# Storing the last half of y on two engines and passing it on tile by tile through its layer norm, gate and output projection

## The diff under test

The last stage's store is divided: ScalarE stores tiles 0 and 1, VectorE stores tile 2. TensorE sums the mean of the first half tile by tile, each matmul waiting for its own tile, and puts the mean into banks 3 and 4 (it used 0 and 1, which hold the scan's sums). In place of three scalings followed by three gatings, VectorE scales tile 0, and then alternates: scale the next tile, gate the one before it. Each gated tile has its own signal, and the output projection waits for each tile. The variance, the subtraction of the mean and the rest of the layer are as they were.

```diff
+STORES = KH * DT - 1
...
+        LAST_MEAN = [3, 4]
...
-                    norm_sums(e + 1, y, DT, 128, mean384,
-                              lambda j: pe.wait_ge(y_evac, ONE + (it + 1) * (KH * DT)))
+                    for j in range(NH):
+                        for t in range(DT):
+                            if j == 0 and t < DT - 1:
+                                pe.wait_ge(y_evac, ONE + it * STORES + (KH - 1) * DT + t + 1)
+                            elif j == 0:
+                                pe.wait_ge(y_last, it + 1)
+                            mm = pe.matmul(ps[:, LAST_MEAN[j], :], mean384, y[:, t, j * HALF:(j + 1) * HALF],
+                                           start=t == 0, stop=t == DT - 1)
+                        mm.then_inc(ln_mean, 1)
+                    square_sums(e + 1, DT, 128, mean384)
...
-                            pe.wait_ge(ln_out, 2 * (e + 1) + j + 1)
-                            project(g, CP, lambda t: out_w[:, t, m * CP:(m + 1) * CP],
-                                    lambda t: y[:, t, j * HALF:(j + 1) * HALF], DT)
+                            for t in range(DT):
+                                if t < DT - 1:
+                                    pe.wait_ge(y_out, it * (NH * (DT - 1)) + j * (DT - 1) + t + 1)
+                                else:
+                                    pe.wait_ge(ln_out, 2 * (e + 1) + j + 1)
+                                mm = pe.matmul(ps[0:CP, A0 + g % RING, :], out_w[:, t, m * CP:(m + 1) * CP],
+                                               y[:, t, j * HALF:(j + 1) * HALF], start=t == 0, stop=t == DT - 1)
+                            mm.then_inc(proj_done, 1)
...
-                        for d in range(DT):
+                        for d in range(DT if kh + 1 < KH else DT - 1):
...
-                    if gate is not None:
-                        for t in range(tiles):
-                            i = dve.scalar_tensor_tensor(out=dst[0:p, t, cols], in0=dst[0:p, t, cols], scalar=gain[0:p, t:t + 1],
-                                                         in1=rstd[0:p, cols], op0=ALU.mult, op1=ALU.mult)
-                        i.then_inc(ln_scaled, 1)
-                        dve.wait_ge(ln_scaled, 2 * e + j + 1)
-                        for t in range(tiles):
-                            i = dve.scalar_tensor_tensor(out=dst[0:p, t, cols], in0=dst[0:p, t, cols], scalar=shift[0:p, t:t + 1],
-                                                         in1=gate[0:p, t, cols], op0=ALU.add, op1=ALU.mult)
-                        i.then_inc(ln_out, 1)
-                        continue
...
+            def normalise_y(e, it, gain, shift):
+
+                for j in range(NH):
+                    cols = slice(j * HALF, (j + 1) * HALF)
+                    dve.wait_ge(ln_mean, 2 * e + j + 1)
+                    dve.tensor_tensor(y[:, :, cols], y[:, :, cols], spread(ps[:, LAST_MEAN[j], :], DT), ALU.subtract).then_inc(ln_cen, 1)
+                for j in range(NH):
+                    cols = slice(j * HALF, (j + 1) * HALF)
+
+                    def scale(t):
+                        dve.scalar_tensor_tensor(out=y[:, t, cols], in0=y[:, t, cols], scalar=gain[:, t:t + 1],
+                                                 in1=rstd[:, cols], op0=ALU.mult, op1=ALU.mult)\
+                            .then_inc(y_scaled if t < DT - 1 else ln_scaled, 1)
+
+                    def gated(t):
+                        if t < DT - 1:
+                            dve.wait_ge(y_scaled, (it * NH + j) * (DT - 1) + t + 1)
+                        else:
+                            dve.wait_ge(ln_scaled, 2 * e + j + 1)
+                        dve.scalar_tensor_tensor(out=y[:, t, cols], in0=y[:, t, cols], scalar=shift[:, t:t + 1],
+                                                 in1=z[:, t, cols], op0=ALU.add, op1=ALU.mult)\
+                            .then_inc(y_out if t < DT - 1 else ln_out, 1)
+
+                    dve.wait_ge(ln_rstd, 2 * e + j + 1)
+                    dve.wait_ge(ln_cen, 2 * e + 2)
+                    scale(0)
+                    for t in range(1, DT):
+                        scale(t)
+                        gated(t - 1)
+                    gated(DT - 1)
...
-                    normalise(e + 1, y, y, DT, 128, seg(wout, SEG_OUT, "ong"), seg(wout, SEG_OUT, "onb"), gate=z)
+                    j = stage(KH - 1)[1]
+                    dve.wait_ge(acc_done, FREE_H + (it + 1) * (BODIES_L * BODY))
+                    dve.tensor_scalar(walk(y[:, DT - 1, :], stage(KH - 1)[2], j),
+                                      ps[:, Y0 + DT - 1, :].rearrange("p (a c) -> p a c", a=HR), 1.0, None, ALU.mult)\
+                        .then_inc(y_last, 1)
+                    normalise_y(e + 1, it, seg(wout, SEG_OUT, "ong"), seg(wout, SEG_OUT, "onb"))
```

More of the change, by code:

```diff
@@ L216, in build_program @@
         exp_done, mult_done, scan_done, hc_done, acc_done = sem("exp_done"), sem("mult_done"), sem("scan_done"), sem("hc_done"), sem("acc_done")
-        y_evac, carry_saved = sem("y_evac"), sem("carry_saved")
+        y_evac, y_last, carry_saved = sem("y_evac"), sem("y_last"), sem("carry_saved")
+        y_scaled, y_out = sem("y_scaled"), sem("y_out")
         u_ready, u_abs, u_exp, u_w1, u_ln = sem("u_ready"), sem("u_abs"), sem("u_exp"), sem("u_w1"), sem("u_ln")
@@ L243, in _ @@
                     sp.dma_start(win[:, :], w_in[bass.ds(l, 1)].rearrange("l p w -> (l p) w")).then_inc(win_loaded, 16)
-                    sp.wait_ge(y_evac, ONE + it * (KH * DT))
+                    sp.wait_ge(y_evac, ONE + it * STORES)
                     sp.sem_inc(space_seen, 1)
@@ L280, in _ @@
                                     sp.dma_start(crep[:, m, :], row(N + n)).then_inc(c_copied[m], 16)
-                sp.wait_ge(y_evac, ONE + (b + 1) * (depth * KH * DT))
+                sp.wait_ge(y_evac, ONE + (b + 1) * (depth * STORES))
                 sp.dma_start(wtail[:, 0:W_TAIL], w_tail).then_inc(tail_loaded, 16)
@@ L302, in norm_sums, with square_sums @@
                     mm.then_inc(ln_mean, 1)
+                square_sums(e, tiles, p, mean)
+            def square_sums(e, tiles, p, mean):
                 for j in range(NH):
@@ L432, in scan_body @@
                         if first:
-                            pe.wait_ge(y_evac, ONE + it * (KH * DT) + kh * DT)
+                            pe.wait_ge(y_evac, ONE + it * STORES + kh * DT)
                         accumulate(gb, 0, start=first)
@@ L774, in spread, with normalise @@
                 return v.unsqueeze(1).to_broadcast([v.shape[0], tiles, HALF])
-            def normalise(e, src, dst, tiles, p, gain, shift, gate=None):
+            def normalise(e, src, dst, tiles, p, gain, shift):
                 for j in range(NH):
```

## What the kernel has to compute

```python
def vss_block(x, p):
    xn = layer_norm(x, n1g, n1b)
    xv, z = jnp.split(xn @ in_w, 2, axis=-1)
    z = jax.nn.silu(z)
    ...
    ys = ssm_scan(xs, delta, A, Bs, Cs) + Ds[None, :, :, None] * xs
    y0 = ys[:, 0] + ys[:, 2, :, ::-1]
    y1 = ys[:, 1] + ys[:, 3, :, ::-1]
    y1 = jnp.transpose(y1.reshape(b, DI, w, h), (0, 1, 3, 2)).reshape(b, DI, L)
    y = jnp.transpose((y0 + y1).reshape(b, DI, h, w), (0, 2, 3, 1))
    y = layer_norm(y, ong, onb) * z
    x = x + y @ out_w
    h2 = jax.nn.gelu(layer_norm(x, n2g, n2b) @ w1 + b1, approximate=False)
    return x + (h2 @ w2 + b2)
...
for i in range(DEPTH):
    x = vss_block(x, tuple((a[i] for a in params)))
```

## Baseline

| | |
|---|---|
| the three runs, median | 27973.67 us |
| the profiled execution | 27973.9 us |
| its span | 27972.1 us |
| granted TensorE clock, mean | 0.943 |
| PE busy | 24576.2 us (88%) |
| DVE busy | 22303.0 us (80%) |
| ACT busy | 20887.2 us (75%) |
| POOL busy | 19258.6 us (69%) |

### One profiled run, no edit

The page is one execution under the profiler, slowest core; times in us unless marked ns, Lnnn a source line. Parts: engine busy times, 40 slices in busy tenths (PEclk is TensorE's granted clock), DMA queues, the critical chain, the costliest instruction groups (busy, mean ns, idle before and its releaser), DMA issues.

```text
span 27972.1 us, 396828 instructions
## 1 busy us (share of the span) xinstructions
PE 24576.2 (88%) x84024; PEld 12405.3 (44%) x84024; DVE 22303.0 (80%) x19728; ACT 20887.2 (75%) x36656; POOL 19258.6 (69%) x9940
## 2 busy tenths in 40 slices
PE   8888888888888888888888888888888888888888
PEld 4444444444444444444444444444444444444444
DVE  8877777777887777777788777777778777777777
ACT  8777777777777777777777777777777777777777
POOL 7766666666766666666676666666677666666666
PEclk9999999999999999999999999999999999999999
DMA  2222222221222222222122222222212222222222
GB/s 76 65 64 65 65 65 65 65 65 61 75 66 65 65 65 65 65 65 65 60 76 66 64 65 65 65 65 65 65 61 76 66 65 65 65 65 65 65 65 61
DMA packets 938690, 1836.37 MB, mean 66 GB/s; under 512 B 105616, under 2 KB 105744, under 8 KB 931088
## 3 DMA queue, kind: packets, MB, share of 16 engines
q1 hardware_dynamic: 936464, 1811.33, 21.1%
HBM read 1788.89 MB, written 22.02 MB: 65 GB/s over the span
## 4 chain that ended last, share of the span: by engine, by line
PE 36%; DVE 21%; issue 18%; ACT 16%; POOL 7%; DVEq 2%; ACTq 1%; POOLq 0%; DMA 0%; SPq 0%
PE ps L401 16%; DVE hb L888 11%; PE ps L316 8%; PE ps L394 6%; POOL hb L1069 5%; ACT scaled L653 4%; DVE y L830 4%; DVE hb L868 3%; ACT a_side L682 3%; ACT ps L682 2%; ACT y L628 2%; PE ps L357 1%; PE ps L306 1%; PE ps L348 1%; PE ps L300 1%
## 5 line engine op out<-in xcount | busy, mean ns | idle before, releaser
L1069 POOL TENSOR_TENSOR hb<-hb,crep 128x1536 f32<-128x1536 f32 x4608 | 15894.4, 3454 | 1476.6 <-DVE hb L888 1281.4
L401 PE MATMUL ps<-hb,cst 128*128 128x512 f32 x27648 | 13387.3, 622 | 1535.8 <-POOL hb L1069 908.0
L401 PEld LDWEIGHTS ps<-hb,cst 128*128 128x128 f32 x27648 | 5098.6, 198 | 6792.0 <-issue 5496.5
L653 ACT ACTIVATE scaled<-xnr,bt 128x384 f32<-128x384 f32 x11520 | 6723.4, 603 | 0.0
L682 ACT ACTIVATE a_side<-work,a_neg 128x512 f32<-128x512 f32 x8640 | 6104.2, 713 | 339.9 <-DVE hb L888 329.1
L888 DVE TENSOR_TENSOR_SCAN hb<-a_side,carry,ps 128x512 f32<-128x512 f32 x4320 | 5232.9, 1261 | 862.3 <-PE ps L394 853.9
L888 DVE TENSOR_TENSOR_SCAN hb<-a_side,ps 128x512 f32<-128x512 f32 x4320 | 4980.7, 1203 | 1136.0 <-PE ps L394 1042.4
L394 PE MATMUL ps<-cst,scaled 128*128 128x128 f32 x34560 | 4741.9, 279 | 583.4 <-DVE hb L888 487.7
L1065 POOL COPY carry<-hb 128x3 f32 x2304 | 434.2, 188 | 6828.0 <-DVE hb L888 6827.8
L394 PEld LDWEIGHTS ps<-cst,scaled 128*128 128x128 f32 x34560 | 3951.2, 142 | 2444.9 <-issue 1139.6
L682 ACT ACTIVATE ps<-work,a_neg 128x512 f32<-128x512 f32 x5184 | 3519.2, 679 | 1498.0 <-DVE hb L888 1440.2
(11 more groups left out here) (118 smaller groups left out, 18571.9 us busy)
## 6 DMA issues: line engine op xcount, KB each, us to landing
crep<-rows_bc SPq DMA_DIRECT2D x4608, 256.0 KB, 3.1
brep<-rows_bc SPq DMA_DIRECT2D x1728, 256.0 KB, 3.3
wout<-w_out SPq DMA_DIRECT2D x36, 1641.0 KB, 7.1
wscan<-w_scan SPq DMA_DIRECT2D x36, 870.0 KB, 4.5
win<-w_in SPq DMA_DIRECT2D x36, 785.0 KB, 4.6
rows_bc<-xd SPq DMA_DIRECT2D x144, 128.0 KB, 2.0
x<-x_in SPq DMA_DIRECT2D x4, 768.0 KB, 5.9
out<-x SPq DMA_DIRECT2D x4, 768.0 KB, 4.4
```

The costliest lines, as they stand in the source:

```text
L401: mm = pe.matmul(ps[:, Y0 + d, :], ident, hb[:, m, d, :], start=start, stop=stop)
L653: nc.scalar.activation(scaled[:, u % SCALED, c, :], du_turned(kh)[:, c, :], ACT.Copy, scale=bt[:, bass.ds(((k * NH + j) * TC + c) * N + i ...
L1069: pool.tensor_tensor(hb[:, nn, :, :], hb[:, nn, :, :], spread_c(crep, nn), ALU.mult)\
```

## Expected

The unoverlapped chain of engines handing on y after the scan was taken to bound each layer: gains of 2.55 and 2.9 us less 0.45 make 5.0 us, 180 us in all, giving 27,794 us, range 27,730 to 27,875.

## On the chip

Faster: a run takes 0.76% less time than it did.

| | before | after |
|---|---|---|
| median of the runs, 6 of each | 27972.21 us | 27758.07 us |
| lowest to highest | 27960.78 to 27983.85 us | 27729.15 to 27766.03 us |
| span of the profiled execution | 27972.1 us | 27751.6 us |
| granted TensorE clock, mean | 0.943 | 0.947 |

The ratio is 0.9924, with a 95% interval of 0.9913 to 0.9935: the change takes 214 us off, 5.9 us a layer.

The account below looks back on a forecast made before the run.

Parts of the forecast that it names:

- Where it acts: After the scan in each layer: nothing overlaps while engines hand y on, so every microsecond of the chain counts, 36 times.
- Store and mean: From first tile stored to first mean: 5.3 us before, 2.75 us after with matmuls starting per tile; gain 2.55 us a layer.
- the 0.74 us put down to the clock: In the mean of y before: its 12 passes take 5.98 us a layer, 0.74 us above full clock.
- Gate and projection: From start of scaling to projection's end: 15.85 us before, 12.9 us after with tile-by-tile gating; gain 2.9 us a layer.
- The allowance of 0.45 us a layer: At the projection: 0.45 us taken off the gain for layers where the shorter idle does not keep the clock up.
- the sum for the edited legs: Store, mean, gate and projection together: 5.0 us a layer, 180 us in all.
- The way to the other side: Small pieces hold the clock at half through mean, variance and projection: 9.3 us a layer, 28,310 us; slower given 0.03.

## Review

### Why the prediction held, and what it had wrong

The time fell from 27972.21 to 27758.07 us (ratio 0.9924, interval 0.9913 to 0.9935), and a fall to 27,794 us had been forecast. The main cause: at the end of each of the 36 layers, where nothing else overlaps, TensorE now begins on the first stored or gated tile, so it idles 1.2 us and 1.1 us where it idled 2.8 us and 3.1 us. That pays twice.

- Overlap. From the first store of y to the first subtraction of its mean, and from the first scaling to the first subtraction from the new x, a layer took 5.72 and 16.54 us in the kernel before once added matmuls of constants held the clock up, and 4.09 and 14.89 us with the change. The overlap is worth 1.63 and 1.65 us, 118 us in all.
- Clock. In the kernel before as it is, these two legs averaged 6.20 and 17.59 us. The remaining 0.48 and 1.05 us, and 0.75 us in the norm of x and the MLP behind them, belong to a clock that stood at half and now does so less often: 82 us. Of these, the 27 us in the norm and the MLP are read from one execution of each kernel. That adding matmuls alone to the kernel before takes off 83 us (27888.69 us, ratio 0.9972) shows that the clock has such a price without any overlap.

These two make 200 us of the 218 us by which the legs of the two traces differ; the other 18 us lie in the scan's part of the layer and are not attributed.

Point by point:

- Where it acts. That every microsecond of this chain counts, 36 times, held: in the trace the edited legs lost 2.11 + 2.70 = 4.81 us a layer, 173 us, and the span lost that and more (220.5 us).
- Store and mean, forecast 2.55 us, measured 2.11. The kernel before was forecast well (0.83 us to the first stored tile and 5.32 us from there, 6.15 us in all, measured 6.20), the kernel after came 0.5 us later than forecast (0.83 and 2.75 us, 3.58 in all, measured 4.09). About half of this is the stores. The forecast read the first tile as stored 0.83 us after the first store began, which is when the second store begins; the first store takes 1.02 us, and 1.14 us with VectorE's beside it, and VectorE took 1.12 us for its tile, not 0.7. TensorE started 1.19 us after the stores' start. The other half is the six passes: counted as 2.62 us by the distance of their starts, they take 2.87 to 2.90 us until the next engine's step. In the forecast for the kernel before, this 0.25 us was part of the 0.74 us put down to the clock and taken to vanish; the clock's share was 0.48 us. The third tile was never what the mean waited for. With ScalarE storing all three tiles the kernel took 27753.19 us and this leg 4.01 us, so VectorE's half of the store is worth nothing.
- Gate and projection, forecast 2.9 us, measured 2.70. The mechanism held: TensorE started 2.2 us after the start of scaling in place of 4.3, and the second half ran unbroken. The end came 13.1 us after the start of scaling and not 12.9: the start was 0.1 us later, and the last pass takes longer than 0.44 us.
- The allowance of 0.45 us a layer for a clock that still falls was not needed. Half clock, a granted clock of 0.5, stood in 9 layers in the mean and in 21 layers in the projection before, in none after. Idles of 1.0 to 1.3 us never brought it down in these legs. That the sum for the edited legs came so close, 180 us against 173, is in part luck: gains counted 0.64 us a layer too high, and an allowance of 0.45 us for a loss that did not come.
- The step that failed is that the sum ended at the projection. The clock was counted as a matter of the two waits alone, but the MLP's first matrix lost 26.8 us of TensorE's time with the same matmuls, and the norm of x and the MLP lost 0.75 us a layer. Their time goes by the clock alone: 50.3 us with no half clock and 53.6 us with 6.8 us of it, in between in proportion, in all layers of the six kernels traced, and half clock there fell from 4.08 to 2.46 us a layer. In the trace the 180 us forecast became 173 us in the edited legs, 27 us in these, and 18 us in the front of the layer, which the change does not touch.
- The way to the other side, work in small pieces that holds the clock at half (28,310 us), did not occur: the mean and the whole projection stand at a granted clock of 1.00.

The parts do not add up, which the forecast by separate terms could not see. With the divided store and the tile-by-tile mean alone the kernel took 27896.17 us, with the tile-by-tile gate and projection alone 27897.08 us: 75 us each, against 214 together. With the mean alone mended, half clock stood in the projection in all 36 layers (18.11 us for that leg, 17.59 before). With the projection alone mended, the norm of x and the MLP held 5.22 us of half clock and took 52.82 us, where the whole change has 2.46 us and 51.52 us. In that kernel and in the one before, where the clock survived the idle before the mean, every layer had half clock behind the projection; where it was lost at the mean, most had none (9 of 9 layers before, 7 of 10 in the other). So with one long idle left, a part of the clock's price is still paid, at that idle or behind it.

The Trainium skill, "TensorE: Matmul & The Clock Gate", Part 1 ("What's actually happening"), says that a gate passes either half or all of the pulses of a 2.4 GHz clock, by how busy TensorE has recently been. The traces agree on the two levels: the clock records hold no other, and 3198 us stand at half in the kernel before, 2955 us after.

What stays open is the front of the layer, from its first norm to the end of the scan, 0.49 us less in the trace of after (18 us). It comes in two lengths, near 679 and near 683.4 us, and the long one has 8 to 11 us more of half clock. 22 layers were long before and 18 after; 20 with the store and mean alone, 19 with gate and projection alone, 19 with ScalarE storing all, 25 with the added matmuls. It is not attributed to the change. Which of the waits loses the clock in a given layer was not predicted either, and the length of the idle does not tell: before the projection it was 3.2 us in layers that lost the clock and in layers that kept it.

### What to carry to other kernels

At a seam where engines hand one tile to the next, let the consumer start on the first piece, and count the producer's last piece only if it is what the consumer would still wait for; here one engine's three stores in a row were as good as two engines side by side. Read the granted clock of the stretch behind each TensorE idle, and of the stretches after that, not only the idle: the price of a wait includes the slow passes that follow. Take both sides of a forecast by one measure: busy time on one side and a distance between starts on the other made a gain of 0.25 us that was not there. Test such changes together as well as apart, since with one of two long idles mended the clock can still be lost at the other or behind it.

### What the runs showed of the hardware

- TensorE's idle of 2.8 us behind the scan (waiting for the stores) was followed by half clock in 9 of 36 layers of the kernel before, and its idle of 3.2 us before the projection (2.8 us in four layers) in 21 of 36, and in 36 of 36 once the first idle was shortened. The same idle thus kept the clock in one layer and lost it in another. Idles of 1.0 to 1.3 us in the same places were followed by full clock in all layers.
- The norm of x and the MLP took 50.3 us with no half clock and 53.6 us with 6.8 us of it, and in between in proportion within 0.1 us, in all 216 layers of six traces: half clock cost about half of its own length where TensorE's passes were what was waited for.
- 252 added matmuls of 384 columns (504 passes, 174.3 us of TensorE's time), placed in two waits of each layer, made a kernel 83 us faster.
- Six passes of 512 columns at full clock took 2.87 us from their first start to the next engine's step, where six times the 0.44 us between their starts is 2.62 us.
- ScalarE's store of a 128x512 bank took 0.57 to 0.59 us when y was walked by rows and 1.02 to 1.08 us by columns, that is with a step of 32 elements (means by stage, kernel before). VectorE's store by columns took 1.12 us.
- ScalarE's first store of the last stage, by columns, took 1.14 us with VectorE's beside it and 1.02 us without. The Trainium skill, "PSUM — Partial Sum Buffer", in "Specifications (TRN2)", quotes that ScalarE and VectorE can access PSUM in parallel at full bandwidth if they do not meet in a bank. The banks differed here and the store was 11% longer, so in this kernel the two did not run side by side for free; whether PSUM, y or something else is the cause was not tried.
